# Attention projections issued three head pairs ahead instead of two, with the third row maximum taken earlier on VectorE

## The chip, the cores and the metric

The kernel runs on one core of one Trainium2 chip. The metric is the device time of one launch in microseconds. TensorE is called PE below, VectorE DVE, ScalarE ACT, GpSimd POOL, and SyncE (which only issues transfers here) SP.

## What is computed

The input x has 16 sequences of 512 tokens with 256 features. In outline:

```python
xn = layernorm(x)
# attention on xn: its own layer norm h, then low-rank projections
c_q, c_kv = h @ w_down_q.T, h @ w_down_kv.T          # 128 wide each
q, k, v = c_q @ w_up_q.T, c_kv @ w_up_k.T, c_kv @ w_up_v.T   # 16 heads of 64
q, k = rope(q), rope(k)
attn = softmax(q @ k.T / 8) @ v
attn = attn @ w_out.T + xn
# expert layer on xn: 8 experts, 1024 tokens each, chosen one after another by top-k of the scores
y = xn[token] + gelu(ln(xn[token]) @ w1[e] + b1[e]) @ w2[e] + b2[e]
out = x + attn + y
```

The order of tokens per expert is found by a search for a threshold: for each expert 11 rounds, each of which counts how many of the scores lie above 7 candidates.

## The kernel before

The program has three stages, one behind the other, with a barrier between them.

**Layer norm.** Four groups of four sequences. DVE takes the statistics, POOL makes the factors per row (`rows`), DVE writes the normalised tokens z into the left half of `zb`, ACT writes the base x + 2 xn (what is later added to both branches) into the right half, PE and ACT make the expert scores. SP loads the next group's x into the buffer that z and base have been read from: the load of sequence k waits for z (`z_ready`) and for the base (`base_ready`) of k. Then SP stores each sequence's `zb`, 1 MB, to `rows_by_seq` in device memory.

**Attention.** 16 sequences (b), and in each 8 pairs of heads (p); g counts pairs over all sequences. Each engine has its own instruction list in an order written out by hand, and the engines meet at semaphores. One pass of the pair loop is called a body. It works on three pairs at once. Body p

- projects k and q of pair p+2 on PE (`project`, L485 to L487, into the single PSUM bank `xb`, "at_mixed"); DVE multiplies them by cosines and sines (`rotate`, L940, "turn k" and "turn q") into `rot`, SP exchanges neighbouring rows by two transfers each (`cross`, L417 and L418, into `crossed`), and POOL adds both (`sum_k` L1056, `sum_q` L1050) into `kr` and `qr`. There is one buffer of each of `rot`, `crossed`, `kr` and `qr`. ACT rounds `qr` and `kr` to the short float (`rounded`, L727, L730), DVE and POOL take the remainders (`k_rest` L924, `q_rest` L929 on DVE and L1043 on POOL), and SP stacks the parts (`stack`);
- takes the row maxima of pair p+1: PE makes the scores roughly in four steps (`maxima(g+1, j)`, L546, j = 0 to 3, all into the two banks `mb`, "at_maxima"), and DVE reduces each (`reduce`, L933, "red(j)"). Step j+1 of PE waits for red(j), since both use `mb`. Then PE turns the maxima over (L551) and ACT copies them;
- makes the exact scores of pair p (`scores`, L564, L565) in four steps kt into two ring buffers, from which ACT takes the exponential (L737), the products with V (`times_v`, L575, into the one bank `po`, "at_out"), and the denominators (`denominators`, L587, into `xb`);
- finishes pair p-1: DVE turns the denominators (`den_rows`, L948), PE merges them (`den_merged`, L594, into `xb`), DVE takes `reciprocals` (L952, L954) and multiplies `po` by them (`normalise`, L961). The first product with V of pair p waits for this (`o_done`), since `po` is one bank.

PE's list in a body is: maxima 0, project k, scores 0, maxima 1, scores 1, project q, scores 2, maxima 2, `den_merged`, scores 3, the count of the expert search (`total`, L602), maxima 3, products with V 0 to 2, the turned maxima, denominators, products with V 3. All users of `xb` follow each other by `x_full` and `x_read`; `x_order` counts them. In body 4 z of the next sequence is turned over (`transpose_z`), in body 5 its `latents` are made, whose last part is a POOL subtraction (L1038) that project k of the next sequence waits for. Behind the eighth body come the output projection (L615) and the `values` of the next sequence. DVE carries a part of the expert search in each body (`route_first`, `route_second`); in the last two sequences POOL scatters the token order instead (L1063, four or five small indirect transfers in a body), behind `sum_q`.

**Experts.** The third stage gathers rows by token order and is not touched.

Of the kernel before, what the change touches and what calls it, by code (L numbers as in the profile page):

```python
# [14 lines left out]
P = 128  # L15
# [20 lines left out]
def layer_norm_stage(nc, t, a, B):  # L36
# [8 lines left out]
    with ExitStack() as c:  # L45
# [13 lines left out]
        zb = sb("ln_zb", [P, GB, TQ, 2 * D])  # L59
# [28 lines left out]
        def _(sp):  # L88
# [25 lines left out]
        def _(dve):  # L114
# [25 lines left out]
            def body(i, last_group):  # L140
                if last_group:
                    round_weights()
                dve.wait_ge(sem["rows_ready"], i + 1)
                for k in range(GB):
                    dve.wait_ge(sem[f"stored{k}"], 16 * i + 16)
                    for q in range(TQ):
                        last = nc.vector.tensor_scalar(zb[:, k, q, 0:D], x[:, k, q], mv[:, k, q, 0:1],
# [49 lines left out]
        def _(act):  # L197
            with act.Fori(0, B // GB) as i:
                act.wait_ge(sem["rows_ready"], i + 1)
                for j in range(GB + 1):  # L200
                    if j < GB:
                        act.wait_ge(sem[f"stored{j}"], 16 * i + 16)
                        for q in range(TQ):
                            last = nc.scalar.activation(zb[:, j, q, D:2 * D], x[:, j, q], ACT.Identity,
                                                        bias=rows[:, 2, j, q:q + 1], scale=rows[:, 1, j, q:q + 1])
                        last.then_inc(sem["base_ready"], 1)
                    if j:
                        k = j - 1
                        act.wait_ge(sem["zt_full"], GB * i + k + 1)
                        act.wait_ge(sem["score_full"], GB * i + k + 1)  # L210
                        for kd in range(KD):
                            last = nc.scalar.activation(normT[:, k % 2, kd], ps_z[:, k % 2, kd], ACT.Identity,
                                                        bias=t["ffn_b"][:, kd:kd + 1], scale=t["ffn_g"][:, kd:kd + 1])
                        last.then_inc(sem["norm_ready"], 1)
# [37 lines left out]
def attention_stage(nc, t, a, B):  # L252
# [18 lines left out]
    with ExitStack() as c:  # L271
# [21 lines left out]
        mx = sb("mx", [P, MROWS])  # L293
        mrows = sb("mrows", [MROWS, P], R)
# [8 lines left out]
        w = sb("rt_work", [P, 10, NT])  # L303
# [31 lines left out]
        z_loaded, res_loaded, res_stored, reload = sem("z_loaded"), sem("res_loaded"), sem("res_stored"), sem("reload")  # L335
        rt_step, rt_count, rt_list, rt_rows, rt_scattered = [
# [5 lines left out]
        PV0, O0, OUT0, STORED0 = 2, 1, 1, 16  # L342
        PER_SEQ = TQ + PAIRS * TQ + 2

        def ring_local(b, kind, p=0, kt=0):
# [4 lines left out]
            if kind == "z":  # L350
                return TQ + 5 * TQ
            if kind == "c":
                return TQ + 6 * TQ + 1
            return TQ + TQ * p + kt + (0 if last else (p >= 5) + (p >= 6))
# [4 lines left out]
        def x_order(kind):  # L359

            order = []
            for p in range(PAIRS):
                ahead = p + 2 < PAIRS or kind != "odd_last"
                order += [("k", p + 2), ("q", p + 2)] if ahead else []
# [13 lines left out]
        X = {kind: {u: n for n, u in enumerate(x_order(kind))} for kind in KINDS}  # L378
        X_EVEN, X_ODD, X_EVEN_LAST = [len(X[kind]) for kind in KINDS[:3]]

        def x_uses(i, odd, last):

            before = 4 + (X_EVEN + X_ODD) * i + ((X_EVEN_LAST if last else X_EVEN) if odd else 0)
# [21 lines left out]
        def _(sp):  # L405
# [35 lines left out]
            def body(i, odd, last_two):  # L441
                b, last = 2 * i + odd, last_two and odd == 1
                xs = x_uses(i, odd, last_two)
                for p in range(PAIRS):
# [6 lines left out]
                    if not last or p + 2 < PAIRS:  # L451
# [1066 lines left out]
```

## Time and profile before

| | us |
|---|---|
| median of 3 runs | 3257.17 (3253.25 to 3263.53) |
| the profiled execution | 3254.68 |
| its span, first to last instruction | 3252.8 |
| mean granted clock of PE | 0.914 of full speed |

The span leaves 1.9 us of the profiled execution outside. The granted clock is the share of TensorE's 2.4 GHz that the chip gave; it takes two levels here, 1.2 and 2.4 GHz, so 0.90 over a window means that a fifth of the window ran at the lower one. Idle time in brackets stands before the instruction in whose row it is, with what ended it.

### The profile page before, as it was taken

What the parts mean: (1) busy time and instruction counts of PE and PEld (TensorE: products, weight loads), DVE (VectorE), ACT (ScalarE), POOL (GpSimd) and SP (SyncE); (2) the same over time, 40 slices, a digit from 0 to 9 for tenths busy, and PEclk for the clock granted to TensorE, in tenths of its full rate; (3) what the DMA queues carried; (4) which work ended last, traced back from release to release, by engine and by line L of the source; (5) the groups of instructions that cost most, each with busy time, mean ns of one, the idle gap of its engine ahead of it and who ended that gap; (6) DMA issues with size and microseconds to landing.
All of it is one profiled execution on the core that took longest, in us unless ns stands there. A gap on an engine that the chain in (4) does not pass through costs nothing. (4 is left out here: it accounts for less than half of the span.)

```text
span 3252.8 us, 43436 instructions
## 1 busy us (share of the span) xinstructions
PE 2807.8 (86%) x12978; PEld 1713.7 (53%) x12978; DVE 2105.6 (65%) x3174; ACT 1174.9 (36%) x1575; POOL 871.4 (27%) x657
## 2 busy tenths in 40 slices
PE   3579988998889888988898889888988887599998
PEld 1244545554545455545454545454545453388887
DVE  4468675867586758675867586758675545256665
ACT  3434343434343434343434343434343322133332
POOL 2122221212121212121213121312132433234433
PEclk8779999999999999999999999999999888799999
DMA  6322221222122212222222222222223322232431
GB/s 221 141 65 69 59 69 56 68 59 67 57 69 59 66 57 69 59 66 58 68 59 66 60 66 60 65 60 66 62 62 59 55 50 49 60 117 92 126 114 39
DMA packets 161957, 234.92 MB, mean 72 GB/s; under 512 B 34096, under 2 KB 79152, under 8 KB 161712
## 3 DMA queue, kind: packets, MB, share of 16 engines
q1 hardware_dynamic: 151344, 206.80, 22.2%
q0 software_dynamic: 10368, 25.21, 2.4%
q8 instruction: 110, 1.80, 0.2%
q14 instruction: 135, 1.11, 0.1%
HBM read 63.59 MB, written 33.59 MB: 30 GB/s over the span
## 5 line engine op out<-in xcount | busy, mean ns | idle before, releaser
L737 ACT ACTIVATE at_probs<-at_ring 128x1024 f32<-128x1024 f32 x512 | 525.4, 1026 | 777.9 <-PE at_ring L565 777.8
L933 DVE TENSOR_REDUCE at_mx<-at_maxima 128x2 f32<-128x1024 f32 x512 | 624.0, 1219 | 166.0 <-PE at_maxima L546 161.7
L575 PE MATMUL at_out<-at_probs,at_V 128*64 128x512 f32 x2048 | 624.9, 742 | 0.8 <-DVE at_oT L961 0.8
L546 PE MATMUL at_maxima<-at_kA,at_qC 128*128 128x512 f32 x1024 | 374.5, 449 | 210.7 <-DVE at_mx L933 171.7
L1056 POOL TENSOR_TENSOR at_kr<-at_rot,at_crossed 128x512 f32<-128x512 f32 x128 | 164.2, 1283 | 1308.1 <-DMA at_crossed<-at_rot 1308.1
L564 PE MATMUL at_ring<-at_qC,at_kA 128*128 128x512 f32 x1024 | 437.6, 427 | 27.1 <-issue 27.1
L565 PE MATMUL at_ring<-at_qD,at_kB 65*128 65x512 f32 x1024 | 423.6, 414 | 0.0
L546 PEld LDWEIGHTS at_maxima<-at_kA,at_qC 128*128 128x128 f32 x1024 | 181.0, 200 | 365.9 <-DVE at_mx L933 204.2
L575 PEld LDWEIGHTS at_out<-at_probs,at_V 128*64 128x64 f32 x2048 | 153.3, 166 | 396.4 <-issue 388.2
L940 DVE TENSOR_TENSOR at_rot<-at_mixed,at_turns 128x1024 f32<-128x1024 f32 x256 | 313.5, 1225 | 56.8 <-PE at_mixed L487 42.7
L924 DVE TENSOR_TENSOR at_kA<-at_kr,at_kA 64x512 fp32r<-64x512 f32 x256 | 204.8, 800 | 195.3 <-ACT at_kA L730 187.8
L727 ACT CAST at_qC<-at_qr 64x512 fp32r<-64x512 f32 x256 | 157.7, 616 | 417.3 <-POOL at_qr L1050 414.2
L1050 POOL TENSOR_TENSOR at_qr<-at_rot,at_crossed 128x512 f32<-128x512 f32 x128 | 162.0, 1266 | 346.2 <-DVE at_qD L929 295.3
L587 PE MATMUL at_mixed<-at_probs,ones 128*32 128x512 f32 x2048 | 246.2, 598 | 9.2 <-DVE at_rt_work L857 9.2
L564 PEld LDWEIGHTS at_ring<-at_qC,at_kA 128*128 128x128 f32 x1024 | 207.7, 203 | 77.3 <-issue 32.2
L1043 POOL TENSOR_TENSOR at_qD<-at_qr,at_qC 64x512 fp32r<-64x512 f32 x128 | 212.1, 1657 | 107.7 <-ACT at_kA L730 107.5
L565 PEld LDWEIGHTS at_ring<-at_qD,at_kB 65*128 65x128 f32 x1024 | 207.7, 203 | 43.4
L615 PE MATMUL at_maxima<-at_wo,at_oT 128*128 128x256 f32 x1024 | 228.9, 382 | 0.0
L615 PEld LDWEIGHTS at_maxima<-at_wo,at_oT 128*128 128x128 f32 x1024 | 192.0, 190 | 37.8 <-issue 13.0
L1274 PE MATMUL ff_ps_o<-ff_w,ff_hh 128*128 128x256 f32 x1536 | 201.8, 283 | 9.3 <-DVE ff_hh L1365 9.3
L1274 PEld LDWEIGHTS ff_ps_o<-ff_w,ff_hh 128*128 128x128 f32 x1536 | 197.5, 188 | 20.5 <-DVE ff_hh L1365 12.0
L948 DVE STREAM_TRANSPOSE at_rec<-at_mixed 128x512 f32<-128x512 f32 x128 | 91.8, 717 | 136.9 <-PE at_mixed L587 124.7
(163 smaller groups left out, 3479.4 us busy)
## 6 DMA issues: line engine op xcount, KB each, us to landing
at_crossed<-at_rot SPq DMA_DIRECT2D x512, 128.0 KB, 2.0
at_qC<-at_qC SPq DMA_DIRECT2D x256, 128.0 KB, 2.2
at_kB<-at_kA SPq DMA_DIRECT2D x256, 128.0 KB, 2.4
rows_scratch<-ln_zb SPq DMA_DIRECT2D x16, 1024.0 KB, 8.5
at_zr<-rows_scratch SPq DMA_DIRECT2D x32, 512.0 KB, 3.5
ff_raw<-in_w SPq DMA_DIRECT2D x16, 1024.0 KB, 8.0
ln_x<-in_x SPq DMA_DIRECT2D x16, 512.0 KB, 3.8
rows_scratch<-at_zr SPq DMA_DIRECT2D x16, 512.0 KB, 3.3
```

Of the source, the lines that this page charges most:

```text
L546: last = T.matmul(mb[:, i], qC[:, par, head, q * P:(q + 1) * P], kA[:, par, head], start=True, stop=True)
L564: T.matmul(slot[:, head], kA[:, par, head, keys], qC[:, par, head], start=True, stop=False)
L565: last = T.matmul(slot[:, head], kB[0:DH + 1, par, head, keys], qD[0:DH + 1, par, head], start=False, stop=True)
L575: last = T.matmul(po[head * DH:(head + 1) * DH], V[:, kt, h * DH:(h + 1) * DH], probs[:, p % 2, kt, head], start=(kt == 0), stop=(kt == TQ ...
L587: last = T.matmul(xb[r:r + 32], t["ones"][:, 0:32], probs[:, p % 2, 2 * half + j, head], start=(half == 0), stop=(half == TQ // 2 - 1))
L615: last = T.matmul(mb[:, q // 2, (q % 2) * D:(q % 2 + 1) * D], oT[:, p, q * P:(q + 1) * P], wo[:, p], start=(p == 0 and q % 2 == 0), stop=( ...
L737: A.activation(probs[:, p % 2, kt], ring[ring_local(b, "S", p, kt) % 2][:], ACT.Exp, scale=SCALE).then_inc(ring_read, 1)
L924: V_.tensor_tensor(kA[o, par, head], kr[s], kA[s, par, head].bitcast(F32), ALU.subtract).then_inc(alo_ready, 1)
L933: V_.tensor_reduce(mx[:, 2 * j:2 * j + 2], mb[:], AX.X, ALU.max, negate=True).then_inc(m_read, 1)
L940: V_.tensor_tensor(rot[:, 0 if what == "q" else 1], xb[:].unsqueeze(1).broadcast_to([P, 2, S]), turns[:], ALU.mult).then_inc(x_read, 1)
L1043: G.tensor_tensor(qD[0:DH, p % 2, 0], qr[0:DH], qC[0:DH, p % 2, 0].bitcast(F32), ALU.subtract).then_inc(qlo_ready, 1)
L1274: last = T.matmul(acc(q), xx, ww, start=(f == 0 and m == 0 and q % 2 == 0), stop=(f == NF - 1 and m == 2), skip_group_check=True)
```

## The change

AHEAD = 3. Body p now projects, rotates and crosses k and q of pair p+3, while POOL still adds those of pair p+2, so the addition works on what the body before has rotated and crossed. As `rot`, `crossed`, `qr` and `kr` stay single, turn k waits for `sum_k` of this body and turn q for `sum_q`; `sum_q` waits for DVE's `q_rest`, which is therefore issued between red(0) and turn k instead of behind red(2). red(2) moves ahead of `reciprocals` and `normalise`. z and the latents of the next sequence move one body forward (to bodies 3 and 4). The prologue projects, rotates and crosses one pair more.

The base is no longer written in the layer-norm stage: `zb` has only z, the stores are 512 KB each, and DVE copies the two factors per row into `base_rows` (128x32). In attention, DVE copies 8 columns of them in body 2, SP loads x (not the stored base) into `zr` in body 5, and ACT makes the base from it in body 6 (`residual`, four activations of 128x256). The work space of the expert search shrinks from 10 to 7 rows by using `ge` for short-lived values.

The core of the diff:

```diff
-        zb = sb("ln_zb", [P, GB, TQ, 2 * D])
+        zb = sb("ln_zb", [P, GB, TQ, D])
...
                     sp.wait_ge(sem["z_ready"], GB * i + k + 1)
                     sp.sem_inc(sem["passed"], 1)
-                    sp.wait_ge(sem["base_ready"], GB * i + k + 1)
-                    sp.sem_inc(sem["passed"], 1)
                     if not last:
                         load(i + 1, k)
...
-                    sp.dma_start(t["rows_by_seq"][GB * i + k], zb[:, k]).then_inc(sem[f"stored{k}"], 16)
+                    sp.dma_start(t["rows_by_seq"][GB * i + k][:, :, 0:D], zb[:, k]).then_inc(sem[f"stored{k}"], 16)
...
+        AHEAD = 3
+        Z_AT, C_AT = PAIRS - AHEAD - 2, PAIRS - AHEAD - 1
...
-                    if not last or p + 2 < PAIRS:
+                    if not last or p + AHEAD < PAIRS:
                         for what in ("k", "q"):
-                            cross(x_at(xs, (what, p + 2)), what, g + 2)
+                            cross(x_at(xs, (what, p + AHEAD)), what, g + AHEAD)
...
-                            project(x_at(xs, (what, p + 2)), what, p + 2, b + (p + 2) // PAIRS)
+                            project(x_at(xs, (what, p + AHEAD)), what, p + AHEAD, b + (p + AHEAD) // PAIRS)
...
+            for j, what in enumerate(("k", "q")):
+                project(4 + j, what, 2, 0)
             each_pair(pe, body)
...
+            def residual(b):
+                act.wait_ge(base_taken, b + 1)
+                act.wait_ge(res_loaded, 16 * b + 16)
+                for q in range(TQ):
+                    last = A.activation(zr[:, q], zr[:, q], ACT.Identity, bias=base[:, 1, q:q + 1], scale=base[:, 0, q:q + 1])
+                last.then_inc(base_ready, 1)
...
                     red(0)
+                    if nxt:
+                        q_rest(g + 1, p + 1)
                     turn("k")
                     red(1)
                     turn("q")
+                    red(2)
                     if p:
                         reciprocals(xs, g - 1, p - 1)
                         normalise(b, last, g - 1, p - 1)
-                    red(2)
                     if ("total", p) in X[xs[1]]:
                         take_total(xs, p)
-                    if nxt:
-                        q_rest(g + 1, p + 1)
                     red(3)
```

**DVE, the middle of a body.** The names are `at_rot` for a turn, `at_mx` for a row maximum, `at_rec` and `at_oT` for reciprocals and normalisation. Before, from turn q on:

```order
L940 TENSOR_TENSOR at_rot<-at_mixed,at_turns 128x1024
L951 REGISTER_ALU
L952 RECIPROCAL at_rec_col<-at_mixed 128x16
L954 STREAM_TRANSPOSE at_rec<-at_rec_col 128x512
L960 REGISTER_ALU
L961 TENSOR_TENSOR at_oT<-at_out,at_rec 128x512
L932 REGISTER_ALU
L933 TENSOR_REDUCE at_mx<-at_maxima 128x2
L794 REGISTER_ALU
L795 COPY at_rt_tot<-at_mixed 128x7
L929 TENSOR_TENSOR at_qD<-at_qr,at_qC 64x512
```

Now, from turn q on:

```order
L949 TENSOR_TENSOR at_rot<-at_mixed,at_turns 128x1024
L941 REGISTER_ALU
L942 TENSOR_REDUCE at_mx<-at_maxima 128x2
L960 REGISTER_ALU
L961 RECIPROCAL at_rec_col<-at_mixed 128x16
L963 STREAM_TRANSPOSE at_rec<-at_rec_col 128x512
L969 REGISTER_ALU
L970 TENSOR_TENSOR at_oT<-at_out,at_rec 128x512
L803 REGISTER_ALU
L804 COPY at_rt_tot<-at_mixed 128x7
L941 REGISTER_ALU
L942 TENSOR_REDUCE at_mx<-at_maxima 128x2
```

The third row maximum has moved ahead of the reciprocal, the transposition and the product `at_oT`, and the `at_qD` remainder (`q_rest`) is gone from behind the count.

**DVE, the start of a body.** `at_kA` is `k_rest`, `at_qD` is `q_rest`. Before, from the remainder of k to turn k:

```order
L924 TENSOR_TENSOR at_kA<-at_kr,at_kA 64x512
L932 ISA
L933 TENSOR_REDUCE at_mx<-at_maxima 128x2
L937 REGISTER_ALU
L939 REGISTER_ALU
L940 TENSOR_TENSOR at_rot<-at_mixed,at_turns 128x1024
```

Now, with the same ends:

```order
L933 TENSOR_TENSOR at_kA<-at_kr,at_kA 64x512
L941 ISA
L942 TENSOR_REDUCE at_mx<-at_maxima 128x2
L938 TENSOR_TENSOR at_qD<-at_qr,at_qC 64x512
L946 REGISTER_ALU
L948 REGISTER_ALU
L949 TENSOR_TENSOR at_rot<-at_mixed,at_turns 128x1024
```

One more subtraction stands between the first row maximum and turn k, and so ahead of everything that follows in the body.

**PE, the end of the prologue.** `at_maxima` are the first pair's maxima, `at_mixed` a projection, `at_ring<-at_wv` the first of the values. Before:

```order
L546 MATMUL at_maxima<-at_kA,at_qC 128x512 x8
L551 MATMUL at_maxima<-ident,at_mx 8x128
L394 UNCONDITIONAL_BRANCH
L394 ISA
L485 MATMUL at_ring<-at_wv,at_cl 128x512
L486 MATMUL at_ring<-at_wv,at_cl 128x512
```

Now:

```order
L544 MATMUL at_maxima<-at_kA,at_qC 128x512 x8
L549 MATMUL at_maxima<-ident,at_mx 8x128
L483 MATMUL at_mixed<-at_cl,at_wk 128x512
L484 MATMUL at_mixed<-at_cl,at_wk 128x512
L485 MATMUL at_mixed<-at_cl,at_wk 128x512
L483 MATMUL at_mixed<-at_cl,at_wq 128x512
L484 MATMUL at_mixed<-at_cl,at_wq 128x512
L485 MATMUL at_mixed<-at_cl,at_wq 128x512
L390 UNCONDITIONAL_BRANCH
L390 ISA
L483 MATMUL at_ring<-at_wv,at_cl 128x512
```

Two projections of three matmuls each stand between the first maxima and the values.

## Rows read from the trace of the kernel before

**Rows 1.** The page, part 1: busy time of each engine over the span.
```profile
...
PE 2807.8 (86%) x12978; PEld 1713.7 (53%) x12978; DVE 2105.6 (65%) x3174; ACT 1174.9 (36%) x1575; POOL 871.4 (27%) x657
...
```

**Rows 2.** Waits, 280 to 2600 us: engine line, releaser, us in total, times, longest.
```profile
...
PEld at_maxima L546 <- DVE at_mx L933: 173.4, 127, 2.4
...
PEld at_mixed L594 <- DVE at_rot L940: 34.3, 98, 0.4
...
```

**Rows 3.** Timeline of one pair's body: start, us, engine, line, instruction, [idle before].
```profile
...
1056.22 1.23 DVE L933 TENSOR_REDUCE at_mx<-at_maxima 128x2 f32<-128x1024 f32 x1 [0.20 <-PE at_maxima L546]
...
1057.47 1.22 DVE L940 TENSOR_TENSOR at_rot<-at_mixed,at_turns 128x1024 f32<-128x1024 f32 x1
...
1059.95 1.22 DVE L940 TENSOR_TENSOR at_rot<-at_mixed,at_turns 128x1024 f32<-128x1024 f32 x1
...
1061.23 0.40 PE L594 MATMUL at_mixed<-at_rec,merge 128*128 128x16 f32 x2
...
1061.66 0.26 DVE L952 RECIPROCAL at_rec_col<-at_mixed 128x16 f32<-128x16 f32 x1 [0.49 <-PE at_mixed L594]
...
1062.70 0.69 DVE L961 TENSOR_TENSOR at_oT<-at_out,at_rec 128x512 f32<-128x512 f32 x1
1063.31 1.22 DVE L933 TENSOR_REDUCE at_mx<-at_maxima 128x2 f32<-128x1024 f32 x1
...
1064.58 0.73 PE L546 MATMUL at_maxima<-at_kA,at_qC 128*128 128x512 f32 x2 [1.80 <-DVE at_mx L933]
1064.62 0.69 DVE L929 TENSOR_TENSOR at_qD<-at_qr,at_qC 64x512 fp32r<-64x512 f32 x1
...
1065.24 4.49 PE L575 MATMUL at_out<-at_probs,at_V 128*64 128x512 f32 x12
...
1065.48 1.26 POOL L1050 TENSOR_TENSOR at_qr<-at_rot,at_crossed 128x512 f32<-128x512 f32 x1 [2.57 <-DVE at_qD L929]
...
1067.99 1.76 POOL L1043 TENSOR_TENSOR at_qD<-at_qr,at_qC 64x512 fp32r<-64x512 f32 x1 [1.25 <-ACT at_kA L730]
...
```

**Rows 4.** Windows: length, busy PE, PEld, DVE, ACT, POOL, then PEclk, DMA share, GB/s.
```profile
...
966.73:1127.17 160.44, 146.09 (x650) 82.69 (x648) 113.27 (x171) 61.68 (x81) 38.86 (x26) 0.93 0.22 63
1127.17:1291.00 163.83, 145.88 (x644) 82.90 (x642) 114.34 (x171) 61.65 (x81) 38.61 (x26) 0.93 0.22 62
1004.41:1018.03 13.62, 13.36 (x66) 7.32 (x65) 10.57 (x15) 7.65 (x10) 4.32 (x3) 1.00 0.39 116
1055.45:1072.73 17.28, 15.48 (x70) 7.88 (x68) 13.94 (x26) 6.63 (x9) 4.31 (x3) 0.90 0.22 62
1106.96:1127.77 20.81, 17.10 (x67) 8.55 (x65) 13.95 (x15) 6.62 (x9) 8.36 (x5) 0.84 0.16 45
2681.54:2704.58 23.04, 17.21 (x67) 8.59 (x66) 12.57 (x14) 6.62 (x9) 8.49 (x8) 0.85 0.18 48
...
```

**Rows 5.** Timeline of a sequence's first body, at full clock: products with V.
```profile
...
1012.24 2.79 PE L575 MATMUL at_out<-at_probs,at_V 128*64 128x512 f32 x12
...
```

**Rows 6.** Transfers to landing: 1000 to 1120 us first, then 2640 to 2760 us.
```profile
...
at_qC<-at_qC SPq DMA_DIRECT2D x14, 128.0 KB, 2.2
...
at_qC<-at_qC SPq DMA_DIRECT2D x12, 128.0 KB, 8.1
...
```

**Rows 7.** Timeline of the layer-norm stage: third group's start, then the stage's end.
```profile
...
56.99 5.26 DVE L147 TENSOR_SCALAR ln_zb<-ln_x,ln_mv,ln_rows 128x256 f32<-128x256 f32 x16 [0.44 <-POOL ln_rows L194]
...
60.37 8.90 SPq L90 DMA_DIRECT2D ln_x<-in_x  x4
...
72.81 1.41 DVE L119 BATCH_NORM_STATS2 ln_stats<-ln_x 128x6 f32<-128x256 f32 x4 [2.04 <-DMA ln_x<-in_x]
...
127.01 3.49 SPq L103 DMA_DIRECT2D rows_scratch<-ln_zb  x4
...
133.84 0.19 DVE L161 COPY scores<-ln_ps_t 128x32 f32<-128x32 f32 x1 [0.47 <-PE ln_ps_t L247]
140.10 0.39 SPq L407 DMA_DIRECT2D at_zr<-rows_scratch  x1
...
```

More of the change, by code:

```diff
@@ L198, in _ @@
             with act.Fori(0, B // GB) as i:
[L199 to L214, printed above, removed]
+                for k in range(GB):
+                    act.wait_ge(sem["zt_full"], GB * i + k + 1)
+                    act.wait_ge(sem["score_full"], GB * i + k + 1)
+                    for kd in range(KD):
+                        last = nc.scalar.activation(normT[:, k % 2, kd], ps_z[:, k % 2, kd], ACT.Identity,
+                                                    bias=t["ffn_b"][:, kd:kd + 1], scale=t["ffn_g"][:, kd:kd + 1])
+                    last.then_inc(sem["norm_ready"], 1)
         @block.tensor
@@ L475, in _ @@
                         stack(0, 0, head)
+            for j, what in enumerate(("k", "q")):
+                cross(4 + j, what, 2)
             each_pair(sp, body)
@@ L625, in body @@
                     g = PAIRS * b + p
-                    ahead = not last or p + 2 < PAIRS
+                    ahead = not last or p + AHEAD < PAIRS
                     nxt = not last or p + 1 < PAIRS
@@ L647, in body @@
                     scores(b, g, p, 3)
-                    if p == 4 and not last:
+                    if p == Z_AT and not last:
                         transpose_z(b + 1, ring_at(b, "z"))
-                    if p == 5 and not last:
+                    if p == C_AT and not last:
                         latents(b + 1, ring_at(b, "c"))
@@ L680, in _ @@
             maxima_rows(0)
+            for j, what in enumerate(("k", "q")):
+                project(4 + j, what, 2, 0)
             each_pair(pe, body)
@@ L761, in body @@
                         rounded(g + 2, p + 2, 1, None)
-                    if p == 4 and not last:
+                    if p == Z_AT and not last:
                         normed(b + 1, ring_at(b, "z"))
-                    if p == 5 and not last:
+                    if p == 6:
+                        residual(b)
+                    if p == C_AT and not last:
                         latent(b + 1, ring_at(b, "c"), x_at(xs, ("q", PAIRS - 1)) + 1)
@@ L967, in body @@
                     g = PAIRS * b + p
-                    ahead = not last or p + 2 < PAIRS
+                    ahead = not last or p + AHEAD < PAIRS
+                    after = not last or p + 2 < PAIRS
                     nxt = not last or p + 1 < PAIRS
@@ L1029, in _ @@
             k_rest(1, 1, 0)
+            for j, what in enumerate(("k", "q")):
+                rotate(4 + j, what, 2)
             each_pair(dve, body)
@@ L1077, in body @@
                         sum_q(g + 2)
-                    if p == 4 and not last:
+                    if p == Z_AT and not last:
                         rest(hs[:, 1], h32[:], hs[:, 0], hhi_ready, b + 2, hlo_ready)
-                    if p == 5 and not last:
+                    if p == C_AT and not last:
                         rest(cl[:, 1], h32[:], cl[:, 0], chi_ready, b + 2, clo_ready)
```

85 lines of the change are left out of this document (47 added, 38 removed).

## The prediction

> **What bounds the kernel now.** I read the busy shares first, then the waits over the even part of attention, the timeline of one body, windows over bodies and sequences, and last the two edges. PE is busy 86% of the span and DVE 65% [rows 1], so the end is set by PE together with whatever PE waits for. Of its waits the largest is for DVE's row maximum: 173.4 us in 127 places, where the next wait on DVE of note, for turn q, is 34.3 us in 98 [rows 2]. The timeline shows where it stands [rows 3]. I count from the body's start at 1055.45, its first maxima [rows 4]. DVE ends turn q at 1061.17, then takes the reciprocal, its transposition and the normalisation, and starts red(2) at 1063.31. PE has been through its list at 1062.78 and stands 1.80 us until maxima 3 can start at 1064.58.
>
> The second loss follows from the first. After this stand the twelve products with V take 4.49 us [rows 3]; in a sequence's first body, which has nothing of a pair before it to finish, the same twelve take 2.79 [rows 5]. That body has clock 1.00 and lasts 13.62; the one of rows 3 has 0.90 and lasts 17.28 [rows 4]. So the body loses 1.80 by standing and 4.49 - 2.79 = 1.70 by running at 1.2 instead of 2.4 GHz right after. Over sequence 5 it adds up: 160.44 long, PE busy 146.09, so 14.35 idle, and at clock 0.93 some 11.2 lost to the lower level; for sequence 6 it is 17.95 idle and about 11.5 [rows 4].
>
> **The body after the change, step by step.** All at full clock, t = 0 at the first maxima, durations and distances from rows 3.
> - red(0) starts at 0.77 as now. `q_rest` (0.69, some 0.66 to the next start) goes in behind it at 2.02; turn k then starts at 2.68 and not at 2.02; red(1) at 3.83, done 5.05, just in time for maxima 2, which PE reaches at 5.2; turn q runs from 5.1 to 6.32. Now it ended at 5.72.
> - PE's `den_merged` shares its bank with turn q and stands now already for that. It moves from 5.78 [the row at 1061.23] to 6.36: a new wait of 0.58. Scores 3 ends at about 7.55.
> - red(2) runs from 6.3 to 7.5, so maxima 3 is no longer held by it. The reciprocal starts at 7.5 and not at 6.21; the count (`total`), which shares its bank, can start at 7.85: a wait of 0.3. Maxima 3 goes at 8.10 instead of 9.13.
> - `normalise` starts 1.04 behind the reciprocal as now (1061.66 to 1062.70), at 8.54, and ends at 9.23; the products with V can start at 9.33. PE would be there at 8.76: a wait of 0.57. Before they started at 9.79 (1065.24). So the order itself brings only 0.46.
> - From there to the next body PE takes 1018.03 - 1012.24 = 5.79 at full clock [rows 4, 5], so the body is 15.12 long. The same sum closes for now: 9.79 + 5.79 + 1.70 = 17.28.
> Of 2.16 gained in a body 1.70 is the clock. What stands is split into 0.58, 0.3 and 0.57 with matmuls between, 1.45 together, instead of 1.80 in one piece. Whether the clock holds is the step on which most rests. For it speaks that a body that stands shortly, like that of 1004.41 (0.26 idle), has 1.00 [rows 4]. Against it, that 1.45 in all is not far from 1.80, and that no row lies between. I take it that one such body in five still falls.
>
> **What is hidden, and by what.** Moving the additions: `sum_k` can start with this body's `k_rest` done at 0.6 and ends at 1.9, ahead of turn k at 2.68; `sum_q` starts with `q_rest` done at 2.7 and ends at 4.0 (1.26, rows 3), 1.1 ahead of turn q. ACT can round q and k right behind its fourth exponential, at 8.8; now it can't before 11.3, when POOL's addition of q ends (1065.48 + 1.26). So DVE's wait for it at the body's end goes. DVE's own list adds to some 14.9 in a body (13.94 busy and seams of about 0.05 each, rows 4), under 15.12, so it hides, but barely. The transfers of `cross` now have a body's time for their 2 us. The longer search steps of bodies 1 and 4 had pushed `den_rows`; the 2.5 us that DVE gains at the end of a body take these in, so I count body 1 at 15.2 like the others. Body 0 loses: `q_rest` ahead costs 0.4.
>
> POOL's `q_rest` takes 1.76 where it meets DVE's subtraction of the same operands, and the twice as wide addition alone takes 1.26 [rows 3]: two subtractions at once cost one of them time. Now DVE's `k_rest` comes up to 0.6 behind POOL's start, as red(3) ends at about 10.6 and ACT's rounding at 10.0. The Trainium skill, "SBUF — State Buffer", section "SBUF: two separate sides", states for this an exclusive lock for the whole instruction, won by whichever starts first; POOL's 1.76 agrees with it. By it DVE, not POOL, would wait here, and the sum would be 3055 (the third rival below) and not 3020.
>
> **The sum over attention.** Sequence 5 without idle and lower clock is 160.44 - 14.35 - 11.2 = 134.9. Now added: six bodies with 1.5 of idle, body 0 with 0.7, and body 5, where project k waits for the last POOL part of the latents (body 6 now, 1106.96 in rows 4: 3.71 idle, of which 1.8 is red(2)'s) with 2.85 + 1.1; minus 1.2 where z and latents cover a wait. That is 12.4. Clock: 1.7 behind the latents' wait, and a fifth of six bodies by 1.7, makes 3.7 less what bodies 3 and 4 don't show, 2.7. Together 150.0, so -10.4; adding the bodies up one by one (35.0 with the boundary, 14.0, 15.2, 15.2, 15.25, 17.9, 19.5 + 1, 15.1) gives 148.2, so -12.2. I take -11.2 for each of 14 sequences: **-157**.
>
> In the last two sequences a body takes 23.04 at 0.85 clock [rows 4], about 22 over eleven of them: POOL's scatters stand behind `sum_q`, and stacking transfers land in 8.1 us instead of 2.2 [rows 6]. With the additions at the head of the body the scatters start 6 us earlier and are through before the last parts of a body are issued. Bounds: no gain but the 2.16 per body (24), or down to 15.3 (74). I take 17.2 per body, nearer the second: -53, and -4 at the boundaries: **-57**.
>
> **Layer norm.** The next loads start at 60.37, when ACT has made the first base, and follow its pace (8.90 for four); their last statistics start at 72.81. With z alone the fourth load can go when DVE is through z, at 56.99 + 5.26 = 62.25. It lands in about 3.8, so these statistics start at 66.2: 6.6 saved, three times: -20. At the end SP stores from 127.01 on and attention starts at 140.10, while the scores are ready at 133.84 [rows 7]; half the bytes stored right after z end sooner, and the scores decide: -5. Together **-25**, between -10 (if the stores or PE's pace take its place) and -32. The residual in ACT (four activations, under 2.5 in body 6) stands beside ACT's idle half of the body: 6.63 busy of 17.28 [rows 4]. DVE's two copies are 8 or 128 columns.
>
> **Prologue.** Two projections at low clock and a turn between them (1.7 + 1.3 + 1.3) ahead of the values: **+4**.
>
> 3254.7 (the profiled execution, 2.5 under the median shown) - 157 - 57 - 25 + 4 = **3020**.
>
> **Rivals.**
> 1. The clock still falls in most bodies, since three short waits count like one long. For it: 1.45 of standing within 3.6 us. Against: each is a third of what there is now. Price: four to five more falls of 1.7 in each of 14 sequences, +95 to +119, less if DVE catches up behind them: 3125. Chance 0.20.
> 2. Forecast: it holds in four of five. 3020, own range 2965 to 3060. Chance 0.63.
> 3. DVE becomes the bound: if its `k_rest` waits until POOL's subtraction is done, 1.26 - 0.6 = 0.65 more, its list is 14.9 + 0.65, some 15.5 a body, 0.4 on 84 bodies: 3055. Against: what DVE waits for POOL there, its next small steps don't wait again. Chance 0.12.
> 4. Slower than before: the lead isn't there. Turn q is held by `sum_q`, since `qr` and `rot` are single; `sum_q` comes behind POOL's `q_rest`, `sum_k` and DVE's `q_rest`. POOL's slack here is 1.1. If POOL is late, PE stands before `den_merged` in one piece, the clock falls, and a body is 15.12 + 1.70 + the delay. With the 78 saved elsewhere (0.93 a body over 84) it is slower once the delay is over 1.4, so `sum_q` 2.5 late; at a delay of 2.0 the time is 3254.7 + 84 x 1.54 - 78 = 3306. Against it: POOL is busy 4.31 of 17.28 [rows 4]. Chance 0.04.
> That the change does nothing, within 0.3% (about what runs of this kernel can tell from no change), needs gains and losses to cancel between 1 and 4: 0.01.
>
> The range takes in rivals 1 and 3 up to 3125, and below it the clock never falling, 17 better in the last sequences and 5 in layer norm: 2960. Faster 0.95, within 0.3% 0.01, slower 0.04.
>
> **What would show it.** Bodies 15.1 to 15.4 long with clock 1.00 in four of five; no wait of PE at maxima 3 for red(2), and instead about 0.6 at `den_merged` for turn q, 0.3 at the count, 0.6 at the products with V for `at_oT`; ACT's rounding without a wait for POOL; a wait of project k of about 2.9 us in body 5; last bodies of about 17; attention's first load at about 115. It is wrong if PE's clock stays at 0.90 in the ordinary body (rival 1), if DVE shows no idle time and `den_rows` comes late (3), or if turn q waits for POOL (4).

## The result and the profile after

| | before | after |
|---|---|---|
| median, us | 3259.59 | 3145.68 (3138.67 to 3149.22, 4 runs) |
| span of the profiled execution | 3252.8 | 3146.6 |
| mean granted clock | 0.914 | 0.941 |
| first maxima of attention, from the span's start | 177.56 | 160.08 |
| from there to sequence 1 | 141.42 | 143.90 |
| sequences 1 to 13 | 2105.9 | 2023.3 |
| last two sequences, first to last maxima | 346.9 | 349.3 |
| the rest, experts included | 481.0 | 470.1 |

The ratio is 0.965 [0.9624, 0.9675]: faster, but by 114 us where 235 were forecast, and outside the forecast's range. The five last rows are taken from the starts of maxima steps in the two timelines: a sequence begins there with the maxima of its first pair, and the last row runs from the maxima of the last pair to the end of the span. The first 14 sequences gained 80 us with the prologue in them; the last two lost 2.4.

The first page line to compare is that of the busy times [rows 1]; with it the group of the products with V, from part 5 of the page after (busy us, mean ns | idle ahead of them):

```profile
PE 2734.7 (87%) x12978; PEld 1696.1 (54%) x12978; DVE 2131.7 (68%) x3194; ACT 1172.5 (37%) x1575; POOL 829.7 (26%) x657
...
L573 PE MATMUL at_out<-at_probs,at_V 128*64 128x512 f32 x2048 | 495.9, 605 | 53.0 <-DVE at_oT L970 52.4
```

PE is 73 us less busy. The products with V are still 2048 matmuls; they took 742 ns each before and take 605 now, because fewer of them run at 1.2 GHz. So the part of the gain that was to come from the clock is there. Where the rest stayed is in the waits (after, 280 to 2400 us: engine, line, releaser: us in total, times, longest):

```profile
PE at_mixed L483 <- DVE at_rot L949: 71.8, 63, 4.3
PE at_out L573 <- DVE at_oT L970: 41.4, 69, 0.9
...
DVE at_rot L949 <- POOL at_kr L1071: 62.2, 26, 2.4
...
PEld at_mixed L483 <- DVE at_rot L949: 117.8, 95, 4.7
```

The wait at maxima 3 for red(2), 173.4 us in [rows 2], is gone from the head of the list. A new one stands there: projections (L483) wait up to 4.7 us for DVE's turn (`rot`), and DVE's turn in 26 places 2.4 us for POOL's addition of k (`sum_k`, L1071). 26 places are two in each sequence of the window, not one in each body.

The windows over sequence 5 show which bodies (length, then busy PE, PEld, DVE, ACT, POOL, granted clock, DMA share, GB/s):

```profile
928.73:1083.47 154.74, 142.00 (x651) 82.10 (x649) 114.42 (x172) 63.35 (x86) 36.32 (x26) 0.96 0.23 66
...
993.23:1008.32 15.09, 14.21 (x70) 7.24 (x68) 14.21 (x23) 6.63 (x9) 3.83 (x3) 1.00 0.25 71
1008.32:1023.34 15.02, 14.85 (x78) 8.16 (x76) 13.73 (x26) 7.91 (x11) 2.57 (x2) 1.00 0.25 71
1023.34:1047.13 23.79, 19.06 (x86) 11.77 (x84) 15.53 (x24) 9.79 (x13) 6.51 (x4) 0.86 0.20 53
1047.13:1067.99 20.86, 17.36 (x72) 9.69 (x70) 14.70 (x24) 6.51 (x9) 8.11 (x5) 0.84 0.26 77
```

Bodies 2 and 3 are 15.1 long at clock 1.00, as forecast (against 17.28 at 0.90 in [rows 4]). Body 4 is 23.79 where 17.9 was forecast, body 5 20.86 where 20.5 was. The timeline of body 2 and then of body 4 (start, us, engine, line, instruction, [idle before <- releaser]):

```profile
999.46 0.40 PE L592 MATMUL at_mixed<-at_rec,merge 128*128 128x16 f32 x2
...
1001.09 0.38 PE L600 MATMUL at_mixed<-at_rt_cnt,ones 128*128 128x7 f32 x2 [0.21 <-DVE at_rec_col L961]
1001.33 0.71 PE L544 MATMUL at_maxima<-at_kA,at_qC 128*128 128x512 f32 x2
1001.74 0.69 DVE L970 TENSOR_TENSOR at_oT<-at_out,at_rec 128x512 f32<-128x512 f32 x1
...
1002.49 2.79 PE L573 MATMUL at_out<-at_probs,at_V 128*64 128x512 f32 x12 [0.45 <-DVE at_oT L970]
1003.18 1.26 POOL L1058 TENSOR_TENSOR at_qD<-at_qr,at_qC 64x512 fp32r<-64x512 f32 x1 [5.86 <-ACT at_kA L730]
1003.67 1.32 DVE L933 TENSOR_TENSOR at_kA<-at_kr,at_kA 64x512 fp32r<-64x512 f32 x1
...
1023.61 1.05 ACT L702 CAST at_hs<-at_h 128x1024 fp32r<-128x1024 f32 x1
...
1024.74 2.39 POOL L1053 TENSOR_TENSOR at_hs<-at_h,at_hs 128x1024 fp32r<-128x1024 f32 x1 [12.43 <-ACT at_hs L702]
...
1025.21 2.47 DVE L938 TENSOR_TENSOR at_qD<-at_qr,at_qC 64x512 fp32r<-64x512 f32 x1
...
1027.09 1.71 POOL L1058 TENSOR_TENSOR at_qD<-at_qr,at_qC 64x512 fp32r<-64x512 f32 x1
...
1028.77 1.25 POOL L1071 TENSOR_TENSOR at_kr<-at_rot,at_crossed 128x512 f32<-128x512 f32 x1
...
1030.06 1.23 DVE L949 TENSOR_TENSOR at_rot<-at_mixed,at_turns 128x1024 f32<-128x1024 f32 x1 [2.38 <-POOL at_kr L1071]
...
1031.34 0.79 PE L483 MATMUL at_mixed<-at_cl,at_wq 128*128 128x512 f32 x1 [4.28 <-DVE at_rot L949]
```

In body 4 the reader is to follow the releasers backwards. PE's project q waits 4.28 us for turn k (they share the bank `xb`); turn k waits for `sum_k`, since `rot` is single; `sum_k` stands in POOL's list behind `q_rest` (L1058), and that behind the `rest` of z (L1053), which the change put at the end of body 3. This one waited 12.43 us for ACT's cast of z (`normed`, L702), and ACT came to it only at 1023.61, because it stands last in its own list of body 3. POOL was idle for 12 us and yet late.

### The profile page after: what moved, and what is told of

Its sections match the earlier page's. It is cut to its first block and busy times, and to the rows that moved or that the text cites. A ratio compares the mean times of both kernels' runs of the same rounds, so it can differ in the third digit from the quotient of the medians.

```text
span 3146.6 us, 43493 instructions
## 1 busy us (share of the span) xinstructions
PE 2734.7 (87%) x12978; PEld 1696.1 (54%) x12978; DVE 2131.7 (68%) x3194; ACT 1172.5 (37%) x1575; POOL 829.7 (26%) x657
## 5 line engine op out<-in xcount | busy, mean ns | idle before, releaser
L573 PE MATMUL at_out<-at_probs,at_V 128*64 128x512 f32 x2048 | 495.9, 605 | 53.0 <-DVE at_oT L970 52.4
L544 PE MATMUL at_maxima<-at_kA,at_qC 128*128 128x512 f32 x1024 | 367.4, 442 | 73.7 <-DMA at_qC<-at_qC 64.6
L563 PE MATMUL at_ring<-at_qD,at_kB 65*128 65x512 f32 x1024 | 431.0, 421 | 0.0
L1071 POOL TENSOR_TENSOR at_kr<-at_rot,at_crossed 128x512 f32<-128x512 f32 x128 | 163.4, 1277 | 729.6 <-DVE at_kA L933 723.7
L573 PEld LDWEIGHTS at_out<-at_probs,at_V 128*64 128x64 f32 x2048 | 124.2, 136 | 360.0 <-issue 258.6
L1058 POOL TENSOR_TENSOR at_qD<-at_qr,at_qC 64x512 fp32r<-64x512 f32 x128 | 175.1, 1368 | 522.4 <-ACT at_kA L730 522.3
L933 DVE TENSOR_TENSOR at_kA<-at_kr,at_kA 64x512 fp32r<-64x512 f32 x256 | 240.7, 940 | 17.8 <-ACT at_kA L730 6.3
L1289 PEld LDWEIGHTS ff_ps_o<-ff_w,ff_hh 128*128 128x128 f32 x1536 | 197.6, 189 | 19.8 <-DVE ff_hh L1380 11.3
L754 ACT COPY at_V<-at_ring 128x1024 f32<-128x1024 f32 x64 | 64.9, 1015 | 282.7 <-PE at_ring L485 282.7
```

The lines of the kernel that those rows point to most:

```text
L544: last = T.matmul(mb[:, i], qC[:, par, head, q * P:(q + 1) * P], kA[:, par, head], start=True, stop=True)
L563: last = T.matmul(slot[:, head], kB[0:DH + 1, par, head, keys], qD[0:DH + 1, par, head], start=False, stop=True)
L573: last = T.matmul(po[head * DH:(head + 1) * DH], V[:, kt, h * DH:(h + 1) * DH], probs[:, p % 2, kt, head], start=(kt == 0), stop=(kt == TQ ...
L933: V_.tensor_tensor(kA[o, par, head], kr[s], kA[s, par, head].bitcast(F32), ALU.subtract).then_inc(alo_ready, 1)
L1058: G.tensor_tensor(qD[0:DH, p % 2, 0], qr[0:DH], qC[0:DH, p % 2, 0].bitcast(F32), ALU.subtract).then_inc(qlo_ready, 1)
L1289: last = T.matmul(acc(q), xx, ww, start=(f == 0 and m == 0 and q % 2 == 0), stop=(f == NF - 1 and m == 2), skip_group_check=True)
```

## Experiments

Each kernel is timed against the one before on its own chip; ratios are to before.

**z_later.** The new theory: POOL's list, not the lead as such, makes body 4 long.

```diff
-                    if p == Z_AT and not last:
+                    if p == Z_AT + 1 and not last:
                         rest(hs[:, 1], h32[:], hs[:, 0], hhi_ready, b + 2, hlo_ready)
```

> The changed kernel with POOL's remainder of h (the 128x1024 subtraction after z) issued one body later, behind sum_q of body 4, instead of at the end of body 3's list. Theory 1: in the changed kernel body 4 takes 23.9 us (PE idle 4.3 to 4.7, some 6 to 8 us at the lower clock) because this subtraction stands in POOL's list ahead of body 4's q_rest, sum_k and sum_q, and waits for ACT; then body 4 falls to about 17.0, in 15 sequences: about -100 us, 3040 to 3050. Theory 2: body 4 is slow because the latents themselves are made too soon behind z; then the later subtraction makes the latents wait more, body 4 stays at 23 to 26, and the time is 3145 or more.

Measured: 3063.08 (3059.62 to 3067.09), 0.9384 [0.9367, 0.94]. Windows of bodies 4 and 5 of sequence 5, and POOL and DVE in body 5:

```profile
987.47:1005.92 18.45, 17.62 (x84) 9.91 (x84) 14.37 (x24) 9.63 (x12) 5.05 (x4) 1.00 0.26 68
1005.92:1024.97 19.05, 14.68 (x70) 7.43 (x70) 14.52 (x24) 6.51 (x9) 7.99 (x5) 1.00 0.27 79
```
```profile
1005.79 2.68 POOL L1053 TENSOR_TENSOR at_cl<-at_h,at_cl 128x1024 fp32r<-128x1024 f32 x1 [11.43 <-ACT at_cl L711]
1008.43 1.73 POOL L1058 TENSOR_TENSOR at_qD<-at_qr,at_qC 64x512 fp32r<-64x512 f32 x1
1010.13 1.28 POOL L1071 TENSOR_TENSOR at_kr<-at_rot,at_crossed 128x512 f32<-128x512 f32 x1
...
1011.45 1.23 DVE L949 TENSOR_TENSOR at_rot<-at_mixed,at_turns 128x1024 f32<-128x1024 f32 x1 [2.43 <-POOL at_kr L1071]
```

One line of one engine's list brings 83 us (87 by the ratios), and theory 2 falls: body 4 drops from 23.8 to 18.45 at full clock (16.82 in the even sequences, 17.7 on average, where the forecast had 17.9). The last two sequences do not share in it (353.5 us against 349.3), which is part of why 3063 came and not 3040 to 3050. Body 5 shows the same pattern with the latents (`rest` of `cl`, 11.43 us idle, then `q_rest`, then `sum_k`).

**rests_later.** On top of it, POOL's `q_rest` of the next pair goes behind `sum_q` and ahead of the latents' rest and the scatters, so that `q_rest` is out of the way of the next body's additions. The latents' rest and the scatters still stand ahead of those.

```diff
-                    if nxt:
-                        q_rest(g + 1, p + 1)
                     if ahead:
                         sum_k(g + 2)
                         sum_q(g + 2)
...
+                    if ahead:
+                        q_rest(g + 2, p + 2)
```

> z_later, and POOL's q_rest of pair p+2 moved from the head of the next body to behind sum_q of body p, so that it stands ahead of the remainder of the latents and, in the last two sequences, of the scatters. Theory 1 (POOL's order of list, all through): body 5 loses the 1.7 us of q_rest behind the latents' remainder, 19.5 to about 18, so some -20 beyond z_later; and in the last two sequences the scatters go out behind ACT's rounding, so the stack transfers leave ahead of them and the bodies, 17 to 31 now, come to 16 to 19: another -50. About 2975. Rival: the scatters' transfers delay every other transfer wherever they stand; then the last two sequences stay above 20 a body and the time is about 3020.

Measured: 3025.63 (3013.93 to 3040.74), 0.928 [0.9241, 0.932]. That is nearer to the rival's 3020 than to 2975. The last two sequences fall from 353.5 us in z_later to 307.1, the 50 that the theory had, though a body there still takes 20.5 on average, boundaries included, as the rival had it. Body 5 falls from 19.05 to 17.90 in sequence 5, but only from 19.8 to 19.1 over sequences 1 to 13, since project k of it still stands 2.1 or 2.7 us for the latents and in eight of the thirteen the clock then falls. And behind the last maxima it takes 482.4 us where z_later takes 470.7, 12 us that no theory had.

**acts_early.** On top of that, ACT takes z and the latents right behind its first rounding instead of last in the body.

```diff
+                    if p == Z_AT and not last:
+                        normed(b + 1, ring_at(b, "z"))
+                    if p == C_AT and not last:
+                        latent(b + 1, ring_at(b, "c"), x_at(xs, ("q", PAIRS - 1)) + 1)
                     if nxt:
                         maxima_copied(g + 1)
                     if after:
                         rounded(g + 2, p + 2, 1, None)
-                    if p == Z_AT and not last:
-                        normed(b + 1, ring_at(b, "z"))
...
```

> rests_later, and ACT takes z and the latents from the ring right behind its first rounding, ahead of the copy of the turned maxima, for which it stands 2 to 4 us. Theory: project k in body 5 waits (3.4 us idle, 2 to 4.5 at the lower clock, body 19.5 and 18.8) only because ACT's two passes over the latents and POOL's remainder start when ACT is through with the maxima; then they are done some 3.5 us earlier, body 5 comes to 15.1 to 15.5, 15 bodies by 4: about -60, 2965. Rival: the wait in body 5 moves to another place (POOL's 128x1024 subtraction now meets DVE's remainders or the copy of the maxima comes late and holds the spread and the next scores); then body 5 or body 4 keeps 2 us and the time is 3000 or more.

Measured: 2970.72 (2957.77 to 2976.83), 0.9121 [0.9088, 0.9154]. Window and timeline of body 5 of sequence 5:

```profile
989.40:1005.44 16.04, 14.43 (x72) 7.48 (x70) 14.23 (x25) 6.62 (x9) 3.84 (x3) 1.00 0.32 95
```
```profile
984.34 2.60 POOL L1053 TENSOR_TENSOR at_cl<-at_h,at_cl 128x1024 fp32r<-128x1024 f32 x1 [1.50 <-ACT at_cl L711]
...
990.24 1.29 POOL L1071 TENSOR_TENSOR at_kr<-at_rot,at_crossed 128x512 f32<-128x512 f32 x1 [3.30 <-DVE at_kA L933]
```

The latents' rest starts 5 us before body 5 instead of at its beginning, and `sum_k` waits for DVE again, as in every other body. Body 5 comes to 16.0 (15.1 to 15.5 was expected), and the clock no longer falls in it. With POOL and ACT in order the kernel is 286 us under the one before (by the ratio), instead of 114.

**red2_alone and lead_alone.** The two halves of the change in attention, apart: before with only red(2) ahead of the reciprocals, and after with only red(2) put back.

```diff
                     turn("q")
+                    red(2)
                     if p:
                         reciprocals(xs, g - 1, p - 1)
                         normalise(b, last, g - 1, p - 1)
-                    red(2)
```

> The kernel before with one edit alone: red(2) ahead of the reciprocals and the normalisation, lead still two, base still stored. If this place of red(2) is what gives the clock back, the ordinary body falls from 17.28 to 15.5 to 16.0 with clock 1.00 (turn q ends at 5.72, products with V start near 8.9, but the additions stay late and DVE's list ends late, so project k stands about 1 us): about 3254 - 14 x 8 = 3140. If the clock needs the earlier additions as well (rival), project k's stand makes the clock fall at another place, the ordinary body stays at 17 or more and the time above 3200.

> The changed kernel with red(2) put back behind the reciprocals and the normalisation; lead three, base made in attention. By the prediction's working maxima 3 then waits as before and 0.6 longer, since turn q ends later: products with V at 10.4, clock falls each body, ordinary body about 17.9, against 15.1 in the changed kernel: 84 bodies by 2.8, about 3145 + 235 = 3380. If it is the lead that gives the gain and red(2) is worth nothing (rival), the ordinary body stays near 15 to 15.5 and the time near 3150 to 3180.

Measured: red2_alone 3154.51 (3144.63 to 3157.83), 0.9668 [0.9652, 0.9684]; lead_alone 3398.95 (3387.62 to 3402.17), 1.0402 [1.0378, 1.0427]. An ordinary body of each, first of red2_alone, with DVE's wait at the body's end and the list of waits (280 to 2350 us):

```profile
1171.88:1188.25 16.37, 14.44 (x70) 7.19 (x68) 13.96 (x22) 6.53 (x9) 4.32 (x3) 1.00 0.23 65
```
```profile
1173.85 0.50 PE L485 MATMUL at_mixed<-at_cl,at_wk 128*128 128x512 f32 x1 [1.28 <-DVE at_rec L948]
...
1185.79 0.69 DVE L924 TENSOR_TENSOR at_kA<-at_kr,at_kA 64x512 fp32r<-64x512 f32 x1 [1.50 <-ACT at_kA L730]
```
```profile
PE at_mixed L485 <- DVE at_rec L948: 86.5, 65, 2.2
...
DVE at_kA L924 <- ACT at_kA L730: 157.8, 107, 1.9
```

and then of lead_alone:

```profile
1075.68:1093.35 17.67, 15.75 (x70) 7.79 (x68) 13.45 (x22) 6.63 (x9) 3.83 (x3) 0.90 0.22 61
```
```profile
PE at_maxima L544 <- DVE at_mx L942: 124.6, 84, 1.9
```

Red(2) alone takes the stand of 1.8 us away, and with it the fall of the clock: 108 us for one moved line (0.0332 of 3265), nearly all that the whole change gave, and more than its attention part, if the layer norm's 24 (ln_before, below) are taken off. The ordinary body holds full clock at 16.4, where 15.5 to 16.0 was expected. What is left of a body over 15.1 is a chain that the lead of three cuts: POOL's addition of q is late, ACT rounds late, DVE waits 1.50 for it, `den_rows` comes late, and project k stands 1.28 for the shared bank. The lead alone leaves the wait at maxima 3 with its low clock, adds the long body 4, and is slower than before. Both came out on the side of the first theory, red2_alone 14 us and lead_alone 19 us above its figure.

**lead2_tuned.** A rival for what lies between red2_alone and acts_early: ACT's order, not the lead, brings them. So red2_alone, with ACT taking z and the latents ahead of both roundings.

> red2_alone (lead of two, red(2) ahead of the reciprocals, base stored as before) and ACT taking z and the latents from the ring ahead of its roundings. It asks what the lead of three is worth when the orders around it are mended in both. Red2_alone has ordinary bodies of 16.4 at full clock and 19.75 or 16.7 in body 6, where project k waits for the latents; with ACT earlier that wait goes, body 6 to about 16.5: 3154 - 8 x 3 - a little = 3125. If the lead is worth its 1.3 us per ordinary body, acts_early is below this by 18 (layer norm) + 84 x 1.3 + the last two sequences, 150 or so. Rival: the lead is worth nothing beyond red(2) and the order of lists; then this kernel comes to within 40 of acts_early.

Measured: 3161.63 (3157.55 to 3167.5), 0.9717 [0.9692, 0.9741], no gain over red2_alone, where 3125 was expected: body 6 falls from 18.1 to 16.4 on average over sequences 1 to 13, but body 5 grows from 18.3 to 20.3 and body 4 from 18.3 to 19.1. Ordinary bodies stay at 16.4, and DVE's wait for the rounding stays at 164.5 us in 106 places. The rival falls as far as ACT's order goes. The kernel to compare it with is ln_before (below), which has the layer norm of before and the lead of three with its lists in order: 2997.14, so that lead and POOL's order together are worth 165 us (170 by the ratios). The 190 that separate it from acts_early hold the layer norm too. A lead of two with POOL's list in another order was not run, so these two are not told apart.

**scatters_last and scatters_split.** acts_early with all 64 scatters of the token order behind the last body, and then with 31 of them there (the edit shown is the second).

```diff
-                        scatter_order(range(NT * (k - 1) // (2 * PAIRS - 1), NT * k // (2 * PAIRS - 1)) if k else ())
+                        scatter_order(range(33 * (k - 1) // (2 * PAIRS - 1), 33 * k // (2 * PAIRS - 1)) if k else ())
...
             each_pair(pool, body)
+            scatter_order(range(33, NT))
```

> acts_early with all 64 scatters of POOL issued behind the last body instead of four or five in each of the last 15 bodies. Theory: the bodies of the last two sequences are long (15.0 to 28.2 in rests_later) because the scatters occupy POOL ahead of its additions and delay the transfers of SP; without them these bodies are like all others, 15.0 to 15.5 (16.8 and 17 where those are), and the tail grows by 64 x 1.27 = 81 less what the output projection hides (20): total about 2965 - 35 + 60 = 2990. Rival: they are long because their code is not in the loop; then they stay above 17 without any scatter.

> acts_early, but only 33 of the 64 scatters are spread over the last fifteen bodies, and 31 stand behind the last body. With all 64 in the bodies the time was 2970.7, with all 64 behind them 2975.4: the bodies gained 38 us (first to last maxima, with the granted clock at 1.00 in all of them) and the tail lost 41, of the 81 that 64 scatters take alone. Theory A: about 40 us of scatters beside the ffn's beginning cost nothing, and half as many in the bodies disturb them half as long: half of 38 is gained and the tail loses little: 2950 (2940 to 2960). Theory B: each scatter behind the last body costs the tail its share (41/64 each, so 20 for 31), so that gain and loss cancel: 2965 to 2975. By B no placing of them beats acts_early by what can be measured.

Measured: scatters_last 2975.39 (2972.34 to 2978.44, two runs), 0.9141 [0.9114, 0.9168]; scatters_split 2959.0 (2951.63 to 2964.34), 0.9076 [0.9058, 0.9093]. Transfers from 2224 to 2460 us (KB each, median us to landing) and one window of scatters_last, and the transfers of acts_early over the same stretch:

```profile
at_qC<-at_qC SPq DMA_DIRECT2D x28, 128.0 KB, 2.2
```
```profile
2238.76:2253.77 15.01, 13.97 (x67) 7.02 (x65) 12.22 (x15) 6.63 (x9) 3.83 (x3) 1.00 0.21 60
```
```profile
at_qC<-at_qC SPq DMA_DIRECT2D x24, 128.0 KB, 7.0
```

Without scatters beside them the stacking transfers land in 2.2 us instead of 7.0 and the last bodies are 15.0 long like the others; the last two sequences fall from 295.7 to 263.8 us. So the rival, that these bodies are long because their code is not in the loop, falls. The run takes the scatters away from the transfers and from POOL's list at once; what each of the two costs is not told apart. Behind the last maxima it takes 523.6 us instead of 482.3, so the 64 scatters cost 41 there, half of the 64 x 1.27 = 81 that POOL needs to issue them. With 31 there the last sequences take 274.8 and the tail 494.1: 21 gained (19 expected, half of 38; the two windows above give 32 and not 38) and 12 lost, where theory A had next to nothing and B 20. The result lies between the two, and the ratio's interval ends where that of acts_early begins (0.9088 and 0.9093): a gain of some 12 us, small beside its uncertainty. It is the fastest kernel run here, 301 us under before.

**ln_before.** acts_early with the layer norm and the residual as before the change.

> acts_early, but with the layer norm and the residual as before the change (z and base stored side by side, ACT makes the base, SP loads the next tile behind it, DVE adds what it loads), so that only the attention part of the change is left. Between the two profiles of before and after, the layer norm began the attention 18 us earlier. Theory A: the layer norm gives what the traces show, and the residual in ACT costs nothing in body 6: 2971 + 18 = 2989 (2985 to 2993). Theory B: the residual, or the load of x that replaces the base, costs something in the sixteen last bodies of a sequence (up to 1 us each), and this version is only 2 to 10 slower, 2973 to 2981.

Measured: 2997.14 (2990.77 to 2999.41), 0.9195 [0.9182, 0.9208], 0.0074 of before's time (24 us) over acts_early. Attention's first maxima start at 178.56 instead of 160.74, and 7 us more are in the last two sequences, 303.1 against 295.7. Theory A had up to 2993, and B falls. So this part gives about what was forecast end to end (25), and the residual in ACT costs nothing.

## Why the prediction was wrong

**Right: the ordinary body.** Counted from its start at 993.19 in the timeline of after, `den_merged` starts at 6.27 (forecast 6.36), the count at 7.90 (7.85), maxima 3 at 8.14 (8.10), `normalise` at 8.55 (8.54), the products with V at 9.30 (9.33), and the next body at 15.09 (15.12). The clock held in it, which carried 1.70 of the 2.16; rival 1 is out. PE stands 0.22, 0.21 and 0.45 with matmuls between, not 0.58, 0.3 and 0.57: turn k, not turn q, holds PE first (0.22 at project q), and `den_merged` then comes late enough not to wait. Of bodies 1 to 3 and 6 none fell in the first 14 sequences, where one in five was taken. The prediction found no row between its 1.45 of standing and the 1.80; red2_alone has one: its body above stands 1.93 in all, in pieces of 1.28, 0.22 and 0.45, at clock 1.00. So the sum of the pieces is not what brought the clock down.

**Right: DVE waits for POOL's subtraction, and it hides.** DVE's `k_rest` takes 1.32 instead of 0.69 where POOL's `q_rest` began 0.49 before it, 0.63 more, as rival 3 had it. But DVE is busy 14.21 of 15.09 and the body is no longer than forecast, so rival 3's price was not paid. The Trainium skill, "SBUF — State Buffer", section "SBUF: two separate sides", says that the one of the two that starts first keeps the shared ports for its whole instruction; body 4 shows it at its largest, where DVE's `q_rest`, 0.69 long when alone, starts at 1025.21 within POOL's 2.39 long subtraction, lasts 2.47 and ends 0.55 behind it.

**Wrong, the step with most of the miss: body 4.** The sum took 17.9 for it; the measured mean is 23.9, and 17.7 once POOL's list is mended in z_later. The step that failed is the one on the moved additions, "`sum_k` can start with this body's `k_rest` done at 0.6": it looked at what `sum_k` waits for and not at what stands ahead of it in POOL's list. The change moved z one body forward on all engines, and with it POOL's `rest(hs)` to just ahead of `q_rest`, `sum_k` and `sum_q`, on which the turns now depend. Rival 4 named this mechanism, but for every body and by a wrong measure, POOL's busy share (4.31 of 17.28): an in-order engine is late when it waits, not when it is busy. The Trainium skill, "PSUM — Partial Sum Buffer", section "Engine vs sequencer instructions", calls the queues of ScalarE, VectorE and GpSimd strictly first in, first out; the 12.43 us of idle ahead of 1024.74, with `q_rest` and `sum_k` behind it, are that rule at work. z_later shows the price: 83 us of the 121 by which the gain (235 forecast, 114 measured) fell short.

The rest of that term was not too high. Without the prologue's 4.4 the first 14 sequences gained 84 us and not 157, so 73 are missing, and body 4 alone is on average 6.0 over its 17.9, which makes 84 in 14. In the odd sequences the other bodies came out within 0.4 of the forecast ones (body 5 0.8 shorter). The even sequences have other bodies (a boundary of 37.7 and a body 1 of 16.8, where the odd ones have 34.9 and 15.5), but they had been longer before too, 163.8 against 160.4. In z_later a sequence takes 149.6 against 162.0 before, a saving of 12.3, more than the 11.2 that were written.

**Wrong: the last two sequences.** Forecast -57, measured +2.4, so 59 us are missing here. The step said that with the additions at the body's head the scatters start earlier "and are through before the last parts of a body are issued". They do start earlier, but they are not through. The stacking transfers were held up before the change and still are (8.1 us in [rows 6], 6.1 now), and the crossing ones now are too. The first line is from before, 2640 to 2760 us, the others are from after, 2362 to 2600 us (KB each, median us to landing):

```profile
at_crossed<-at_rot SPq DMA_DIRECT2D x24, 128.0 KB, 2.1
```
```profile
at_crossed<-at_rot SPq DMA_DIRECT2D x40, 128.0 KB, 5.7
...
at_qC<-at_qC SPq DMA_DIRECT2D x20, 128.0 KB, 6.1
order_scratch<-token_ids,at_rt_ge POOLq DMA_INDIRECT x38, 10.0
```

In the next body the scatters stand ahead of POOL's `q_rest` and sums, which turns now depend on. Timeline of after, at the stack and at the sums:

```profile
2382.83 1.22 POOL L1078 DMA_INDIRECT order_scratch<-token_ids,at_rt_ge  x1 [1.98 <-issue]
...
2386.76 0.47 SPq L427 DMA_DIRECT2D at_qC<-at_qC  x1
...
2400.01 1.19 PE L544 MATMUL at_maxima<-at_kA,at_qC 128*128 128x512 f32 x2 [8.10 <-DMA at_qC<-at_qC]
...
2447.98 0.96 POOL L1078 DMA_INDIRECT order_scratch<-token_ids,at_rt_ge  x1 [0.30 <-issue]
2448.96 1.27 POOL L1058 TENSOR_TENSOR at_qD<-at_qr,at_qC 64x512 fp32r<-64x512 f32 x1
2450.18 1.26 POOL L1071 TENSOR_TENSOR at_kr<-at_rot,at_crossed 128x512 f32<-128x512 f32 x1
...
2451.55 1.22 DVE L949 TENSOR_TENSOR at_rot<-at_mixed,at_turns 128x1024 f32<-128x1024 f32 x1 [7.26 <-POOL at_kr L1071]
...
2452.83 0.79 PE L483 MATMUL at_mixed<-at_cl,at_wq 128*128 128x512 f32 x1 [9.02 <-DVE at_rot L949]
```

The stack's transfer, issued at 2386.76, is what maxima 0 waits for until 2400. Bodies 4 and 5 of sequence 14, where the subtractions of z and the latents come on top (POOL waits 14.0 and 18.0 for ACT ahead of them), take 29.8 and 31.4 instead of 20.2 and 23.5. Against z_later, rests_later moves `q_rest` from behind the scatters to ahead of them and brings 46 us in these two sequences; scatters_last, against acts_early, brings 32 more.

Behind its last maxima after is 11 us shorter, which no step forecast. The traces place it, though no run tests it. From the first gather of the experts on, every kernel takes 416 us; the difference lies in the last two pairs. In after the last scatter is issued 0.8 us behind the last maxima, in before 11.0 and in rests_later 11.8. Ahead of the exact scores PE stands 1.3 us in after, twice 5 us in before and once 12.5 in rests_later, which is also where the 12 us of rests_later went.

**Layer norm and prologue, right in the whole, mis-sized in its terms.** The first maxima came 17.5 earlier, against 25 forecast. The prologue's projections stand behind them; from the first maxima to the next pair's it takes 22.3 instead of 17.9, so 4.4 for the 4 forecast. In the third group, from z's start (56.99 before, 53.93 after) to the last statistics, it was 15.82 and is 11.19, so 4.6 saved and not 6.6; the loads issued earlier land in 5.0 us and not in 3.8. Over three groups the scores are ready 12.4 earlier and not 20. The end came as forecast: scores ready at 121.43, first load of attention at 121.93. In acts_early the whole part is worth 24 by ln_before.

## What to carry to other kernels

When a stage is moved, write out what now stands directly ahead of each instruction that has become urgent, on every in-order engine, with the time at which the one ahead can start; an engine that is busy a quarter of the time, like POOL here, can still be what the others wait for. Look first for a single long stand of PE in the ordinary body: one moved reduction gave here nearly as much as the whole restructuring had, and the restructuring gave its share only after two more lists were put in order. Moving an asynchronous job earlier moves it into other traffic; ask what it will run beside.

## What the runs showed of the hardware

- PE keeps the 2.4 GHz level through bodies with 0.3 to 1.0 us of standing in three pieces (clock 1.00 in the body of 15.09 with 0.88 idle), where one piece of 1.80 was followed by the 1.2 GHz level (0.90 in rows 4). In the last sequences of scatters_last, with 1.04 idle in a body, it held as well, and in red2_alone with 1.93 in three pieces.
- A single stand of about 2 us does not always bring the lower level. In after, project k of body 5 stands 2.13 us in sequence 3 and in sequence 5 alike; the body has clock 1.00 (19.06 long) in the one and 0.84 (20.85) in the other. What decides between them no run here shows.
- Transfers of 128 KB land later while small indirect stores are in flight: the stacking ones in 2.2 us without scatters (scatters_last) and in 7.0 with four to five of them in each body (acts_early), though 46 of these moved 0.03 MB in all.
- DVE's 64x512 subtraction, 0.69 alone, took 1.32 beside POOL's 64x512 and 2.47 beside POOL's 128x1024 one.
